# Per-head sums of squares of the keys: which operand of the mask product is held in TensorE

### What is the reference?

```python
def _layernorm(x):
    mu = jnp.mean(x, axis=-1, keepdims=True)
    var = jnp.var(x, axis=-1, keepdims=True)
    return (x - mu) * jax.lax.rsqrt(var + LN_EPS)
...
q, k, v = (qkv[:, :, 0], qkv[:, :, 1], qkv[:, :, 2])
k = _layernorm(k)              # over the 16 entries of a head
gamma = jax.nn.sigmoid(log_gamma).reshape(1, H, 1, 1)
# per token: S = gamma * S + v k^T ; y = S q
...
return y @ W_o.T
```

### What was edited?

The mask of 8 columns is padded with zeros to 32 and becomes the held operand; the squares of a half stream past it, 512 columns at once. The two halves go to partitions 0 to 31 and 32 to 63 of bank 0. ScalarE copies these 64 rows to SBUF (over `ksq`), and four TensorE transposes turn them to tokens on partitions, from where the Newton steps read them with a stride. The eight products of a group become two, placed at one point of the order, and the transposes come after two more value blocks and projection halves. Bank 0's scratch area for the Newton steps moves by 256 columns.

```diff
--- before.py
+++ after.py
@@ -153,7 +153,8 @@
         ident = sb("ident", [P, P])
         identb = sb("identb", [P, P], BF16)
         ones = sb("ones", [P, P])
-        hmask = sb("hmask", [P, HC])
+        hmask_32 = sb("hmask_32", [P, 32])
+        hmask = hmask_32[:, 0:HC]
         pmask = sb("pmask", [P, 2])
         dt_b = sb("dt_b", [P, NPAIR])
         kind_i = sb("kind_i", [P, NPAIR, 2], I32)
@@ -211,7 +212,7 @@
         rot_c, rot_left, rot_half, rot_done = sem("rot_chain"), sem("rot_left"), sem("rot_half"), sem("rot_done")
         xT_tr, xT_ok = sem("xT_tr"), sem("xT_ok")
         k_mm, kT_ok, q_mm, q_ok, pmask_ok = (sem(n) for n in ("k_mm", "kT_ok", "q_mm", "q_ok", "pmask_ok"))
-        ksq_ok, var_mm, v_mm, v_ok = (sem(n) for n in ("ksq_ok", "var_mm", "v_mm", "v_ok"))
+        ksq_ok, sum_mm, sum_ok, var_mm, v_mm, v_ok = (sem(n) for n in ("ksq_ok", "sum_mm", "sum_ok", "var_mm", "v_mm", "v_ok"))
         attn_c, cond_c = sem("attn_chain"), sem("cond_chain")
         s_mm, dec_done, y_mm, yT_ok, o_mm, x1_done = (sem(n) for n in ("s_mm", "dec_done", "y_mm", "yT_ok", "o_mm", "x1_done"))
         x1T_tr, x1T0_ok, x1T1_ok, w1_mm, tanh_ok, sv_mm = (sem(n) for n in ("x1T_tr", "x1T0_ok", "x1T1_ok", "w1_mm", "tanh_ok", "sv_mm"))
@@ -233,7 +234,9 @@
         NS = DC * QR
         Y_BANK = [[bank[4], bank[5]], [bank[6], bank[7]]]
         K_BANK, Q_BANK, V_BANK = bank[0:2], bank[2:4], bank[0:2]
-        scratch = bank[0].rearrange("q (i k) -> q i k", k=PP * NH)
+        sums_T = bank[0][0:2 * 32, :]
+        sums_q = bank[0][:, 0:PP * 64]
+        scratch = bank[0][:, PP * 64:512].rearrange("q (i k) -> q i k", k=PP * NH)
 
 
         def o_bank(g, h):
@@ -367,9 +370,10 @@
                 pool.wait_ge(pool_c, count[0])
 
             pool.memset(ident[:, :], 0.0).then_inc(pool_c, 1)
+            pool.memset(hmask_32[:, HC:32], 0.0).then_inc(pool_c, 1)
             pool.memset(hmask[:, :], 1.0).then_inc(pool_c, 1)
-            count[0] = 2
-            pool.wait_ge(pool_c, 2)
+            count[0] = 3
+            pool.wait_ge(pool_c, 3)
             link(pool.affine_select(out=ident[:, :], in_=ident[:, :], compare_op=ALU.not_equal, fill=1.0, base=0,
                                     pattern=[[-1, P]], channel_multiplier=1))
 
@@ -519,6 +523,10 @@
                 act.wait_ge(k_mm, DC * g + k + 1)
                 act.activation(ksq[:, k, :], K_BANK[k][:, :], ACT.Square).then_inc(ksq_ok, 1)
                 act.activation(kT[:, k, :], K_BANK[k][:, :], ACT.Copy).then_inc(kT_ok, 1)
+
+            def sum_copy(g):
+                act.wait_ge(sum_mm, g + 1)
+                act.activation(ksq[0:2 * 32, 0, :], sums_T, ACT.Copy).then_inc(sum_ok, 1)
 
             def q_copies(g, c):
                 act.wait_ge(q_mm, DC * g + c + 1)
@@ -581,6 +589,7 @@
             k_copies(0, 1)
             act.wait_ge(cs_tr, 1)
             act.activation(cs_T[:, :], bank[4][0:2 * NPAIR, 0:P], ACT.Copy).then_inc(csT_ok, 1)
+            sum_copy(0)
             q_copies(0, 0)
             act.wait_ge(dec_arg, 1)
             act.activation(decay, decay, ACT.Exp).then_inc(dec_exp, 1)
@@ -608,6 +617,7 @@
                 y_copy(g, 0)
                 if g + 1 < G:
                     k_copies(g + 1, 1)
+                    sum_copy(g + 1)
                     q_copies(g + 1, 0)
                 y_copy(g, 1)
                 if g == G - 1:
@@ -859,16 +869,18 @@
                     pe.matmul(o[j][:, :], wT[:, s, 0, cols], xT_lo[:, 0, :], start=False, stop=False)
                     pe.matmul(o[j][:, :], wT[:, s, 1, cols], xT_lo[:, 1, :], start=False, stop=True).then_inc(signal, 1)
 
-            def squares(g, k, half=None):
-                if half != 1:
-                    pe.wait_ge(ksq_ok, DC * g + k + 1)
-                    if k == 0:
-                        pe.wait_ge(kT_ok, DC * g + 1)
-                for p in range(PP) if half is None else range(2 * half, 2 * half + 2):
-                    last = pe.matmul(scratch[:, 0, p * NH + k * HC:p * NH + k * HC + HC], ksq[:, k, p * P:p * P + P], hmask[:, :],
-                                     start=True, stop=True)
-                if k == DC - 1 and half != 0:
-                    last.then_inc(var_mm, 1)
+            def square_sums(g):
+                pe.wait_ge(ksq_ok, DC * g + DC)
+                pe.wait_ge(kT_ok, DC * g + 1)
+                for k in range(DC):
+                    last = pe.matmul(sums_T[32 * k:32 * k + 32, :], hmask_32[:, :], ksq[:, k, :], start=True, stop=True)
+                last.then_inc(sum_mm, 1)
+
+            def turn_sums(g):
+                pe.wait_ge(sum_ok, g + 1)
+                for p in range(PP):
+                    last = pe.transpose(sums_q[:, 64 * p:64 * p + 64], ksq[0:2 * 32, 0, p * P:p * P + P], ident[0:2 * 32, 0:2 * 32])
+                last.then_inc(var_mm, 1)
 
             def project_v(g):
                 pe.wait_ge(kT_ok, DC * g + DC)
@@ -906,9 +918,9 @@
             pe.transpose(bank[4][0:2 * NPAIR, 0:P], cs[:, :, :].rearrange("p k n -> p (k n)"), ident[:, :]).then_inc(cs_tr, 1)
             pe.wait_ge(wl_ok, 1)
             project_x(0, Q_BANK, 0, 0, q_mm)
-            squares(0, 0)
-            squares(0, 1)
+            square_sums(0)
             project_x(0, Q_BANK, 0, 1, q_mm)
+            turn_sums(0)
 
             for g in range(G):
                 c = g - 1
@@ -946,16 +958,14 @@
                     if g:
                         pe.wait_ge(s_sub, g)
                     project_half(g + 1, Q_BANK, 0, 0, 0, q_mm)
-                    squares(g + 1, 0, 0)
+                    square_sums(g + 1)
                     values(g, 1, 0, 1)
                     project_half(g + 1, Q_BANK, 0, 0, 1, q_mm)
-                    squares(g + 1, 0, 1)
                     values(g, 1, 1, 0)
                     project_half(g + 1, Q_BANK, 0, 1, 0, q_mm)
-                    squares(g + 1, 1, 0)
+                    turn_sums(g + 1)
                     values(g, 1, 1, 1)
                     project_half(g + 1, Q_BANK, 0, 1, 1, q_mm)
-                    squares(g + 1, 1, 1)
                     for p in range(PP):
                         project(g, p)
                 else:
@@ -1241,9 +1251,10 @@
                     dve.wait_ge(attn_c, N_LINKS * g + done[0])
 
                 dve.wait_ge(var_mm, g + 1)
-                sums, ve, t, seed = (scratch[:, i, :] for i in range(4))
+                sums = sums_q.rearrange("q (p c k) -> q p c k", p=PP, c=DC)[:, :, :, 0:HC]
+                ve, t, seed = (scratch[:, i, :] for i in range(3))
                 y = rs[:, :]
-                step(dve.tensor_scalar(ve, sums, 1.0 / DK, LN_EPS, ALU.mult, ALU.add))
+                step(dve.tensor_scalar(ve.rearrange("q (p c h) -> q p c h", p=PP, c=DC), sums, 1.0 / DK, LN_EPS, ALU.mult, ALU.add))
                 step(dve.tensor_scalar(seed.bitcast(I32), ve.bitcast(I32), 1, None, ALU.logical_shift_right))
                 step(dve.tensor_scalar(y.bitcast(I32), seed.bitcast(I32), -1.0, RSQRT_SEED, ALU.mult, ALU.add))
                 for n in range(NEWTON):
```

### What did one profiled run look like?

One profiled execution on the slowest core, in us unless ns is written; L12 is line 12 of the kernel. 1 busy time (PEld: TensorE's weight loads), 2 busy tenths in 40 slices (PEclk: granted clock), 3 DMA queues, 4 the chain that ended last, 5 costly groups with the idle time before them and its releaser, 6 DMA issues.

```text
span 324.7 us, 10705 instructions
## 1 busy us (share of the span) xinstructions
PE 290.8 (90%) x4642; PEld 207.6 (64%) x4650; DVE 246.5 (76%) x478; ACT 173.6 (53%) x279; POOL 120.0 (37%) x118
## 2 busy tenths in 40 slices
PE   5886799899999999999999999998988989819882
PEld 5675479589689779779779779885733443303320
DVE  7999959758779759639659638666359999985994
ACT  2781146355456452552552552446289999539940
POOL 6894920871950860870680420020004214200000
PEclk9999599999999999999999999999599999967999
DMA  6944003404303402402501201201062232000345
GB/s 203 295 132 131 2 2 101 166 2 134 130 3 118 147 2 89 176 4 72 191 4 47 87 4 41 94 2 68 0 189 71 73 121 65 0 3 0 146 177 195
DMA packets 18749, 28.30 MB, mean 87 GB/s; under 512 B 1744, under 2 KB 8976, under 8 KB 18704
## 3 DMA queue, kind: packets, MB, share of 16 engines
q1 hardware_dynamic: 18704, 27.64, 25.5%
HBM read 19.21 MB, written 8.42 MB: 85 GB/s over the span
## 4 chain that ended last, share of the span: by engine, by line
PE 69%; DVE 18%; issue 6%; ACT 4%; POOLq 1%; DVEq 0%; ACTq 0%; POOL 0%
PE psum L702 14%; PE psum L743 8%; PE psum L1025 6%; PE psum L768 5%; PE psum L727 5%; PE psum L853 4%; PE psum L857 4%; PE psum L1048 3%; PE psum L868 3%; PE psum L807 3%; DVE arena L1400 3%; PE psum L854 2%; PE psum L855 2%; PE psum L860 2%; PE psum L859 2%
## 5 line engine op out<-in xcount | busy, mean ns | idle before, releaser
L1190 DVE TENSOR_TENSOR arena<-psum,xq_mem 128x512 f32<-128x512 f32 x64 | 39.7, 682 | 7.6 <-PE psum L727 7.6
L418 POOL TENSOR_TENSOR xT_lo<-arena,xT 128x512 fp32r<-128x512 f32 x14 | 17.5, 1273 | 68.6 <-ACT xT L537 68.6
L1025 PE MATMUL psum<-xq_mem,guT 128*128 128x512 bf16 (+1 forms) x156 | 35.9, 379 | 3.9 <-ACT xq_mem L646 2.6
L467 POOL TENSOR_TENSOR arena<-xin,silu 128x1024 f32 (+2 forms) x7 | 13.3, 1893 | 56.3 <-ACT xin L663 56.3
L1204 DVE TENSOR_TENSOR yT_lo<-psum,yT 128x256 fp32r<-128x256 f32 x32 | 12.0, 416 | 27.2 <-ACT yT L531 27.2
L743 PE MATMUL psum<-arena 64*32 64x64 f32 x2048 | 29.6, 226 | 3.4 <-DVE arena L1190 2.6
L1025 PEld LDWEIGHTS psum<-xq_mem,guT 128*128 128x128 bf16 x160 | 15.0, 98 | 24.7 <-issue 4.1
L743 PEld LDWEIGHTS psum<-arena 64*32 64x32 f32 x2048 | 19.7, 108 | 16.5 <-issue 15.7
L1048 PE MATMUL psum<-arena,dT 128*128 128x512 bf16 x94 | 25.1, 411 | 5.2 <-DVE arena L1400 5.0
L658 ACT ACTIVATE silu<-psum,gu_x 128x1024 f32<-128x1024 f32 (+1 forms) x24 | 25.0, 1042 | 5.4 <-PE psum L1025 2.9
L526 ACT ACTIVATE arena<-psum,pmask 128x512 f32<-128x512 f32 x32 | 20.2, 683 | 14.0 <-PE psum L860 12.8
(11 more groups left out here) (223 smaller groups left out, 730.3 us busy)
## 6 DMA issues: line engine op xcount, KB each, us to landing
arena<-in_x SPq DMA_DIRECT2D x9, 512.0 KB, 4.0
x_dram<-arena SPq DMA_DIRECT2D x8, 512.0 KB, 4.0
pooled<-x_dram SPq DMA_DIRECT2D x8, 512.0 KB, 3.7
xin<-in_x_t SPq DMA_DIRECT2D x7, 512.0 KB, 4.8
out<-pooled SPq DMA_DIRECT2D x7, 512.0 KB, 2.8
cs_rows<-cs_dram SPq DMA_DIRECT2D x12, 256.0 KB, 5.1
pooled<-in_w_qkv_t SPq DMA_DIRECT2D x3, 256.0 KB, 4.8
pooled<-in_w_down SPq DMA_DIRECT2D x1, 704.0 KB, 8.2
```

Source lines behind the costliest of these rows:

```text
L1025: mm = pe.matmul(o[:, 512 * half:512 * half + 512], gT[i][:, c, v * P:v * P + P], xq[:, c, bass.ds(TB * n + 512 * half, 512)], start=(c == ...
L1190: dve.tensor_tensor(dec[:, c, r, :, :], bank[S_BANK[r]].rearrange("q (n k) -> q n k", n=PP), two_heads, ALU.mult).then_inc(dec_done, 1)
```

### What were the times without the change?

| | us |
|---|---|
| median of 3 runs | 326.75 |
| lowest, highest | 322.53, 327.02 |
| profiled execution, its own time | 326.45 |
| its span | 324.7 |
| TensorE matmul busy | 290.8 (90%) |
| VectorE busy | 246.5 (76%) |
| ScalarE busy | 173.6 (53%) |
| GpSimd busy | 120.0 (37%) |

### What did the forecast say?

TensorE was taken to bound the kernel where the change acts. Per group 1.28 + 0.44 - 1.36 = +0.36 us, in the seven groups after the first about +2.5 us, hardly less elsewhere: 329.0 us, range 324.0 to 332.0.

### What happened to the run time?

Slower: a run takes 0.99% more time than it did.

| | before | changed |
|---|---|---|
| median of 20 runs, us | 323.75 | 329.31 |
| lowest, highest, us | 321.57, 327.3 | 324.28, 334.0 |
| ratio | | 1.0099, 95% interval 1.0059 to 1.0139 |
| span of the profiled execution, us | 324.7 | 329.4 |

The kernel became slower by about 1%, some 3.2 us. The ratio is taken over the fast runs alone, those within 1.5% of the fastest of the same kernel (10 of the 20 of the changed kernel), which is why it is smaller than the ratio of the two medians, 1.017.

The account below looks back on a forecast made before the run.

Parts of the forecast that it names:

- TensorE bounds the groups where the squares stand: In the sample group the waits run from matmul to matmul without a gap; the squares' four pieces cost 1.36 us.
- The two mask products need 1.28 us, the transposes 0.44 us, so a group costs 0.36 us more: On TensorE per group: 1.28 + 0.44 us come in, 1.36 us of squares go; about +2.5 us in seven groups.
- favourable case: Transposes need 0.1 us, products share the array fully (0.86 us): 0.4 us per group won, time 323.5 us.
- The new waits do not bite: Both halves' squares are ready before TensorE's first product at 116.60 us; ScalarE's extra copy hides behind 2.5 us of matmuls.
- Sums ready earlier gain nothing: In later groups earlier sums gain nothing, because VectorE does its share of the values first.
- In the first group the later sums are absorbed: VectorE opens the Newton steps at 23.97 us, when its own work ends, some 3 us after the squares.
- Hardly anything changes elsewhere: Beside the about +2.5 us in the seven groups after the first, hardly less time was forecast elsewhere.

### Why was the prediction right in the sum and wrong in its terms?

The forecast was 329.0 us from a base of 326.75, or +0.7%; measured was +1.0% (ratio 1.0099, interval 1.0059 to 1.0139). The direction and the size came out, but not for the reasons given, and that the size came out is luck: work that was not added was forecast, and two waits that were not forecast cost about as much. It is luck too that 329.0 us lies next to the measured median of 329.31: the base of 326.75 us, from three runs, was 3 us above the median of twenty.

The main cause of the measured loss is not in the new work on the squares but in two waits of TensorE. Compared were the two kernels, each with the same 64 unused products in an idle place and so with the same granted clock throughout: the difference is 2.2 us of span, and some 2.3 us in time between four runs of each with a mean clock of 0.981 to 0.983. 1.5 us of it lie in the last token group, where TensorE waits longer for its next packet of instructions (pauses of 1.66 us in all against 0.40), and 0.8 us in the six group periods before, where it waits for VectorE. The second wait went when VectorE's chain was made one Newton iteration shorter: the group period fell from 24.88 to 24.67 us. The first was moved by shifting the instructions: with 32 unused products (128 instructions, half a packet) put into an idle place of the changed kernel, the time was that of the kernel before (ratio 0.9997, 0.9952 to 1.0042); with 64 of them, a whole packet, the kernel was slower again (1.0056, 1.0003 to 1.0109); and in the kernel before, with its squares untouched, half a packet more moved the pauses to where the changed kernel has them (1.70 us in one piece, last group 16.65 in place of 15.25 us), though its time (1.0014, 0.9974 to 1.0053) shows no clear rise. So the pauses are shown by the traces to go with the place in the packets; in the times the intervals of these ratios touch or overlap, and they only fit it.

The steps, one by one:

- *TensorE bounds the groups where the squares stand.* Right for the kernel before.
- *The two mask products need 1.28 us, the transposes 0.44 us, so a group costs 0.36 us more.* This step failed. The products took 0.98 us and the transposes 0.39, together 1.37 us against the 1.36 that went. The step had let only two of their four passes overlap. The two products write different column parts of the array and, by the time they took, share it nearly fully: full sharing would be 2 x 0.43 = 0.86 us in the forecast's own reckoning, which had kept that for its favourable case. The Trainium skill, "TensorE: Matmul & The Clock Gate", section "The mechanism", says that tiles of the array can hold different weights and that their matmuls overlap; the 0.98 us for both agree. With one Newton iteration left out in the groups after the first, so that VectorE's chain no longer held TensorE, the period of a group was 24.67 us, 0.09 less than the 24.76 before: TensorE's own work became slightly shorter, not longer by 0.36.
- *The new waits do not bite.* Right as far as it went: TensorE waits neither for the squares nor for ScalarE's extra copy. But it looked at the new waits alone. The missed step is an old wait that had been covered. The last 0.34 us of squares stood between the last value block and the first value projection, beside VectorE's chain: the low part of y, the Newton steps and the residual. That chain had a slack of only 0.13 us: the value projection began 0.95 us after the start of the residual, and 0.82 us after it in the changed kernel, where it has to wait. With the piece gone TensorE waits some 0.2 us per group, 1.4 us in all. That turned a gain of 0.09 us per group into a loss of 0.12 (24.88 against 24.76).
- *Sums ready earlier gain nothing.* Right: VectorE still begins the Newton steps only after the low part of y.
- *In the first group the later sums are absorbed.* Right: VectorE opened the Newton steps at 23.99 us, against 23.97 before.
- *Hardly anything changes elsewhere.* This failed too, and it is the larger half: the last token group (from the seventh to the eighth time that TensorE turns the residual rows) became 1.47 us longer at the same clock, by code that the diff does not touch. In the first traces it was 18.49 against 15.25 us, where the changed kernel's pauses summed to 2.26 us and the longer one, of 1.70 us, was followed by a stretch of 3.4 us at half clock, 1.2 GHz; in the repeat of the same kernel, with pauses of 1.65 us and without that stretch, it was 16.36 us.

So +2.5 us of TensorE work were forecast and there were none; 0.8 and 1.5 us of waits stood in their place. What is left of the roughly 3 us in the ratios (1.0099 and, repeated, 1.0085) above these 2.2 us goes with the granted clock: in the repeat, runs of the two kernels with a mean clock of 0.971 to 0.973 had medians of 325.4 and 323.3 us, 2.1 apart, while over all runs of that session the median clock was 0.962 for the changed kernel and 0.967 for the kernel before. It may be half-clock stretches that follow the pauses. They differ from execution to execution of one kernel (between 215 and 240 us, 13.7 us of half clock in one trace of the changed kernel and 10.2 in another, 6.8 in the kernel before), and that the pauses cause them is not shown. That stays open, as does why one place in the packets costs 0.4 to 1.1 us in the last group and the other 1.6 to 2.3 us.

The pause is a wait for instructions by inference: it has no releaser in the profile, it moves when the stream is shifted by half a packet and returns with a whole one, and in all eight traces the longest one of the last group ends 1.4 to 1.5 us after an instruction packet has landed. Counted over TensorE's loads and products, the first pauses of the last group lie at 8129, 8385 or 8641 instructions, and where there are two they are 256 apart, whichever squares the kernel has: always whole packets apart. The Trainium skill, "Runtime: NRT & Kernel Launch", section "Instruction fetch mechanics", has the instruction memory refilled in blocks of 16 KiB, 256 instructions, and calls the cost of crossing a border "mostly hidden". The size agrees with this case's packets of 16384 bytes and with the 256 instructions between two pauses. That the cost is hidden holds for the token groups before the last (no such pause there in the traces of the two kernels), but not in the last group, with a pause of up to 1.70 us; there the measurement decides.

### What carries over to other kernels?

When work leaves the bounding engine, look not only at the new waits but at what the removed piece had covered: see how much later than the other engine's signal allows the engine goes on, and hold that slack against the piece that goes. Here it was 0.13 us against 0.34 us. In long unrolled TensorE code look at pauses put down to "issue" in the stretch with the most instructions per microsecond; adding or removing instructions far ahead can move them, so count the instructions between two pauses, and compare a variant with a filler of half and of a whole packet before a difference of 1 or 2 us is credited to an edit. Compare stretches only between executions with the same granted clock.

### What did the runs show of the hardware?

- Where 64x32 products follow each other at some 64 records and 64 loads in 0.85 us, TensorE stood still for up to 1.70 us in one piece; the longest pause of each trace's last group ended 1.4 to 1.5 us after a 16384-byte instruction packet had landed, and the packets there took 0.9 to 1.4 us. Two such pauses in a row lay 256 of TensorE's instructions apart.
- Two f32 products of 512 columns with 128x32 held operands, in different column parts, took 0.98 us together; eight f32 products of 8 columns with 128x128 held operands took 1.36 us.
- With 64 small products in an idle stretch of 2.6 us in the first group, both kernels kept full clock until 282 to 284 us in the profiled execution, where the plain kernels dropped to half clock at 34 to 35 us. It is one execution of each; by the times (0.9973, 0.9928 to 1.0017) the gain is not clear of zero.
